# A three-stage decoder layer: the last rotated query block on GpSimd, a new order of stack copies, and the second output projection in pairs of tiles

### Which function is being tuned?

```python
def attention(xq, xkv, Wq, Wk, Wv, rotary):          # bias in the first layer only
    q, k, v = xq @ Wq + bq, xkv @ Wk + bk, xkv @ Wv + bv
    if rotary: q, k = rope(q), rope(k)               # pairs of columns turned by cos and sin
    scores = einsum('bhqd,bhkd->bhqk', heads(q), heads(k)) / sqrt(32)
    return einsum('bhqk,bhkd->bhqd', softmax(scores), heads(v))
x = layernorm(x + attention(x, x, ..., rotary=True) @ W0 + b0)
x = layernorm(x + attention(x, ctx, ..., rotary=False) @ Wo.T)
s = x @ Win + bin_                                    # 64 units, each through 16 inner ones
g = einsum('btmh,mh->btm', relu(s[..., None] * W1 + b1), W2) + b2
x = layernorm(x + g @ Wout + bout)
```

### What was edited?

- The last unit of the first layer, a query block, keeps its shuffle on VectorE, written to a part of prob instead of a PSUM bank; its multiplication by sin, its addition and its low part go to GpSimd. Copies of the second half of the queries wait for it through a semaphore of its own.
- The copies of the first four heads alternate between keys and queries by pair of heads. The first rows of maxima are sent ahead of the first query copy of the second half and of both halves of the next layer's key weights, instead of between those halves.
- The first value products take the high weights of two tiles first and the low weights after them; ScalarE evacuates and rounds in another order, and splits the next key weights behind steps 2, 3, 6 and 7 instead of 0 to 3.
- GpSimd also takes the low part of the bias row, drops waits in its additions, and scales group 0 ahead of the last addition of group 1.
- The end of the second output projection: tiles 0 and 1 get group 2 and then group 3, then tiles 2 and 3 group 2 and then group 3; before, only tile 0 had its group 2 early. The low part of the second half goes to GpSimd. Tile 3's norm there leaves out two small GpSimd operations whose results nobody reads.

```diff
@@ -290,7 +296,7 @@
 
         def rotor(i):
 
-            return (O_ACC, S_ACC)[i % 2]
+            return prob[:, 2, 0] if i == UNITS - 1 else (O_ACC, S_ACC)[i % 2][:, :]
 
 
...
@@ -337,9 +343,11 @@
                 if half and layer == CROSS:
                     sp.wait_ge(unit_split_pool, UNITS - CROSS_DVE)
                 elif layer == CROSS:
-                    sp.wait_ge(unit_split, UNITS + CROSS_DVE)
+                    sp.wait_ge(unit_split, UNITS - 1 + CROSS_DVE)
+                elif half:
+                    sp.wait_ge(last_split, 1)
                 else:
-                    sp.wait_ge(unit_split, KT * half + KT)
+                    sp.wait_ge(unit_split, KT)
                 hi, lo = parts(layer, "q")
                 for a in blocks:
                     slot = 8 * half + 2 * a
...
@@ -389,8 +397,9 @@
             sp.wait_ge(zeros_ready, 1)
             sp.dma_start(bias_ones[98:100, :].bitcast(F32), inv_sum[0:2, 0:P]).then_inc(ones_rows, 16)
 
-            stack_first_keys(SELF, 0, range(2))
-            stack_queries(SELF, 0, range(2))
+            for a in range(2):
+                stack_first_keys(SELF, 0, (a,))
+                stack_queries(SELF, 0, (a,))
             stack_first_keys(SELF, 0, (2,))
             stack_queries(SELF, 0, (2,))
             sp.wait_ge(cos_done, UNITS // 2)
@@ -399,9 +408,9 @@
             stack_first_keys(SELF, 0, range(FIRST, NC))
             stack_queries(SELF, 0, range(FIRST, NC))
             stack_first_keys(SELF, 1, range(1))
+            max_rows(SELF, 0)
             stack_queries(SELF, 1, range(1))
             load_next_keys(0)
-            max_rows(SELF, 0)
             load_next_keys(1)
             stack_first_keys(SELF, 1, range(1, NC))
             stack_queries(SELF, 1, range(1, 2))
@@ -527,7 +536,7 @@
                             pool.wait_ge(s_full, q)
                         pool.tensor_tensor(acc[:, c], p_tile(layer, KT * g)[:, c], p_tile(layer, KT * g + 1)[:, c],
                                            ALU.add).then_inc(acc_added, 1)
-                        if g == ALL_ADDED and c > 1 or g == 1:
+                        if g == ALL_ADDED and c > 1:
 
                             pool.wait_ge(acc_added, acc_count(q, 1, c))
                     if g == ALL_ADDED:
@@ -535,14 +544,14 @@
                         if g == ALL_ADDED:
                             pool.wait_ge(o_scaled, q)
                     for c in range(pool_heads(g)):
+                        if g == 1 and c == pool_heads(g) - 1:
+                            scale_out(layer, 0)
                         pool.wait_ge(g_evac, GI["score", layer, KT * g + 2, c] + 1)
                         pool.wait_ge(acc_added, acc_count(q, 1, c))
                         pool.tensor_tensor(acc[:, c], acc[:, c], p_tile(layer, KT * g + 2)[:, c],
                                            ALU.add).then_inc(acc_added, 1)
-                        if g == ALL_ADDED or g == 1:
+                        if g == ALL_ADDED:
                             pool.wait_ge(acc_added, acc_count(q, 2, c))
-                    if g == 1:
-                        scale_out(layer, 0)
                     between(g)
 
             def ln_scalars(layer, tiles=range(QT)):
...
@@ -557,10 +566,14 @@
 
                         pool.wait_ge(ln_out, ln_count(layer - 1, t))
                     pool.tensor_tensor(ln[:, t, 0:1], mv[:, t, 1:2], eps[:, :], ALU.add).then_inc(ln_small, 1)
-                    pool.tensor_tensor(ln[:, t, 1:2], mv[:, t, 0:1], minus_one[:, :], ALU.mult).then_inc(ln_small, 1)
-                    pool.wait_ge(ln_small, 4 * n + 1)
+                    base, short = small_count(layer, t), layer > SELF and t == QT - 1
+                    if not short:
+                        pool.tensor_tensor(ln[:, t, 1:2], mv[:, t, 0:1], minus_one[:, :], ALU.mult).then_inc(ln_small, 1)
+                    pool.wait_ge(ln_small, base + 1)
                     pool.tensor_tensor(ln[:, t, 2:3], ln[:, t, 0:1], neg_half[:, :], ALU.pow).then_inc(ln_small, 1)
-                    pool.wait_ge(ln_small, 4 * n + 3)
+                    if short:
+                        continue
+                    pool.wait_ge(ln_small, base + 3)
                     pool.tensor_tensor(ln[:, t, 3:4], ln[:, t, 1:2], ln[:, t, 2:3], ALU.mult).then_inc(ln_small, 1)
 
             times_cos(0)
@@ -577,15 +590,26 @@
             times_cos(5)
             split_low("v0", 0, 1)
             times_cos(6)
-            split_low("v0", 1, 3)
+            split_low("v0", 1, 2)
             times_cos(7)
-            split_low("v0", 3, KT)
+            split_low("v0", 2, KT)
+            turned, last = rotor(UNITS - 1), UNITS - 1
+            pool.wait_ge(swapped, UNITS)
+            pool.tensor_tensor(turned, turned, tables[KT - 1][:, 1], ALU.mult).then_inc(last_sin, 1)
+            pool.wait_ge(last_sin, 1)
+            pool.wait_ge(cos_done, UNITS)
+            pool.tensor_tensor(turned, turned, work_of(SELF, last)[1], ALU.add).then_inc(last_turned, 1)
+            pool.wait_ge(part_hi_done, UNITS)
+            pool.tensor_tensor(parts_of(SELF, last)[1], turned, parts_of(SELF, last)[0], ALU.subtract).then_inc(last_split, 1)
             for k in range(KT):
                 pool.wait_ge(o0_hi, k + 1)
                 pool.tensor_tensor(w_lo[SLOT["o0"]][:, k], acc[:, k], w_hi[SLOT["o0"]][:, k],
                                    ALU.subtract).then_inc(o0_lo, 1)
 
             pool.wait_ge(o0_lo, KT)
+            pool.wait_ge(bo_hi, 1)
+            pool.tensor_tensor(o_raw[0:1, :].bitcast(F32R), o_raw[0:1, :], inv_sum[0:1, :],
+                               ALU.subtract).then_inc(bo_lo, 1)
 
             def between_self(g):
                 if g < 2:
@@ -616,6 +640,9 @@
                         pool.tensor_tensor(x_lo[:, t], res[:, t], x_hi[:, t], ALU.subtract).then_inc(res_lo, 1)
 
             attention(CROSS, between_cross)
+            pool.wait_ge(half_hi, 2)
+            pool.tensor_tensor(o_lo[:, NGRP - 1, HALVES[1]], inv_sum[:, HALVES[1]], o_hi[:, NGRP - 1, HALVES[1]],
+                               ALU.subtract).then_inc(half_split, 1)
             ln_scalars(CROSS)
             pool.wait_ge(f_out_in, 16)
             for t in range(QT):
...
@@ -715,6 +752,9 @@
                             for s in q_in[0] + q_in[1]:
                                 act.wait_ge(s, 96)
                             act.wait_ge(q_first_in, 48)
+                        if layer == SELF and n == 1 and c == 0:
+
+                            act.wait_ge(last_split, 1)
                         i = GI["score", layer, n, c]
                         act.wait_ge(g_full, i + 1)
                         if n >= depth(layer):
...
@@ -790,26 +829,27 @@
             split_tile("v0", 0)
             unit(SELF, 6)
             round_unit(5)
-            for k in range(1, KT):
+            split_tile("v0", 1)
+            unit(SELF, 7)
+            for k in range(2, KT):
                 split_tile("v0", k)
-            unit(SELF, 7)
             round_unit(6)
-            round_unit(7)
             value(SELF, 0)
             value(SELF, 1)
+            round_unit(7)
+            value(SELF, 2)
             act.wait_ge(o_raw_in, 16)
             for k in range(KT):
                 act.activation(w_hi[SLOT["o0"]][:, k], acc[:, k], ACT.Identity).then_inc(o0_hi, 1)
             act.wait_ge(bo_in, 16)
             act.wait_ge(ones_rows, 32)
             act.activation(inv_sum[0:1, :].bitcast(F32R), o_raw[0:1, :], ACT.Identity).then_inc(bo_hi, 1)
-            value(SELF, 2)
             value(SELF, 3)
 
             def between_self(n):
 
-                if n < KT:
-                    split_tile("k1", n)
+                if n in (2, 3, 6, 7):
+                    split_tile("k1", n - 2 - 2 * (n > 3))
                 if 11 <= n < 11 + KT:
                     split_tile("ctx", n - 11)
 
...
@@ -1119,23 +1158,17 @@
             for k in range(1, KT):
                 x_low(k)
             block_low("q", 0)
-            for i in range(UNITS):
+            for i in range(UNITS - 1):
                 swap(i)
                 if i >= 1:
                     low_unit(i - 1)
                 times_sin(i)
                 rotated(i)
+            swap(UNITS - 1)
             reduce(SELF, 0, 0)
-            low_unit(UNITS - 1)
+            low_unit(UNITS - 2)
             reduce(SELF, 0, 1)
-            def low_bias(s):
-
-                if s == NC:
-                    dve.wait_ge(bo_hi, 1)
-                    dve.tensor_tensor(o_raw[0:1, :].bitcast(F32R), o_raw[0:1, :], inv_sum[0:1, :],
-                                      ALU.subtract).then_inc(bo_lo, 1)
-
-            lead(SELF, low_bias, 1)
+            lead(SELF, 1)
 
             def between_self(n):
                 if 12 <= n < 12 + KT:
...
@@ -1199,7 +1232,6 @@
             dve.wait_ge(s_read, 2 * NGRP)
             low_half(0)
             inverse_half(1)
-            low_half(1)
             for t in range(QT):
```

(77 more changed lines are left out.)

### What does the profiler show before the change?

One profiled execution on the slowest core, in us unless ns is written; L12 is line 12 of the kernel. 1 busy time (PEld: TensorE's weight loads), 2 busy tenths in 40 slices (PEclk: granted clock), 3 DMA queues, 4 the chain that ended last, 5 costly groups with the idle time before them and its releaser, 6 DMA issues.

```text
span 258.2 us, 3619 instructions; the slowest of 8 cores (253.1 to 258.2 us)
## 1 busy us (share of the span) xinstructions
PE 241.3 (93%) x1200; PEld 149.4 (58%) x1200; DVE 184.3 (71%) x266; ACT 144.9 (56%) x268; POOL 145.2 (56%) x159
## 2 busy tenths in 40 slices
PE   7989979994999999999999999999999998999991
PEld 7868758642444444444887788754444443558850
DVE  2479899962568889865696148878588799367853
ACT  3556644283556668653587235198577675725623
POOL 2099872536809988460078018109999884507254
PEclk9999999998699999999999999999999999999999
DMA  6997899693410040019518459783000000000004
GB/s 143 297 334 250 190 208 272 173 218 91 94 32 1 4 162 3 3 16 354 203 81 195 110 118 206 189 189 97 3 2 3 1 5 0 0 3 3 0 0 162
DMA packets 12266, 28.50 MB, mean 110 GB/s; under 512 B 4437, under 2 KB 4695, under 8 KB 11480
## 3 DMA queue, kind: packets, MB, share of 16 engines
q1 hardware_dynamic: 12248, 28.28, 40.9%
HBM read 14.44 MB, written 1.05 MB: 60 GB/s over the span
## 4 chain that ended last, share of the span: by engine, by line
PE 66%; DVE 12%; POOL 7%; issue 5%; DMA 3%; ACT 3%; SPq 2%; DVEq 0%; ACTq 0%; POOLq 0%
PE g L1432 12%; PE x L1310 10%; PE o_acc L1336 10%; PE g L1270 8%; PE g L1290 6%; PE x L1391 6%; PE s_acc L1352 6%; DMA k_stack<-prob 3%; PE x L1276 3%; DVE acc L1011 2%; SPq L332 2%; POOL w_lo L600 2%; PE x L1549 2%; POOL inv_sum L512 1%; PE x L1536 1%
## 5 line engine op out<-in xcount | busy, mean ns | idle before, releaser
L954 DVE TENSOR_REDUCE neg_max<-x 128x2 f32<-128x1024 f32 x64 | 75.7, 1215 | 18.6 <-PE x L1310 18.5
L736 ACT ACTIVATE prob<-g 128x512 f32<-128x512 f32 x112 | 60.9, 596 | 36.1 <-PE g L1432 31.8
L1432 PE MATMUL g<-q_stack,k_stack 98*128 98x512 f32 x128 | 48.7, 450 | 5.3 <-ACT prob L736 4.0
L1432 PEld LDWEIGHTS g<-q_stack,k_stack 98*128 98x128 f32 x128 | 22.4, 193 | 41.6 <-ACT prob L736 25.2
L1310 PE MATMUL x<-k_stack,q_stack 96*128 96x512 f32 x128 | 39.2, 409 | 0.1
L528 POOL TENSOR_TENSOR acc<-res,prob 128x512 f32<-128x512 f32 x16 | 21.6, 1368 | 18.9 <-PE s_acc L1352 11.8
L528 POOL TENSOR_TENSOR acc<-prob 128x512 f32<-128x512 f32 x16 | 21.6, 1373 | 17.2 <-ACT prob L736 11.6
L1336 PE MATMUL o_acc<-prob,values 128*32 128x512 f32 x224 | 30.7, 620 | 0.2
L1310 PEld LDWEIGHTS x<-k_stack,q_stack 96*128 96x128 f32 x128 | 23.9, 193 | 7.1 <-DVE neg_max L954 1.3
L540 POOL TENSOR_TENSOR acc<-acc,prob 128x512 f32<-128x512 f32 x18 | 24.2, 1359 | 3.0 <-ACT prob L736 2.2
L559 POOL TENSOR_TENSOR ln<-bn_mv,eps 128x1 f32<-128x1 f32 x12 | 3.1, 259 | 31.4 <-DVE bn_mv L1045 31.4
(11 more groups left out here) (186 smaller groups left out, 447.5 us busy)
## 6 DMA issues: line engine op xcount, KB each, us to landing
k_stack<-prob SPq DMA_DIRECT2D x42, 128.0 KB, 2.4
q_stack<-o_hi SPq DMA_DIRECT2D x16, 128.0 KB, 2.7
q_stack<-acc SPq DMA_DIRECT2D x14, 128.0 KB, 2.3
prob<-xT SPq DMA_DIRECT2D x4, 256.0 KB, 5.9
prob<-a_wq SPq DMA_DIRECT2D x4, 256.0 KB, 9.3
acc<-rotary SPq DMA_DIRECT2D x2, 512.0 KB, 8.5
res<-rotary SPq DMA_DIRECT2D x2, 512.0 KB, 11.6
raw<-a_wv SPq DMA_DIRECT2D x1, 1024.0 KB, 10.4
```

Of the source, the lines that this page charges most:

```text
L736: act.activation(p_tile(layer, n)[:, c], G[i % NG][:, :], ACT.Exp, scale=SCALE).then_inc(g_evac, 1)
L954: dve.reduce_max(neg_max[:, a % 2, col:col + 2], X[n % NX][:, :].rearrange("p (t k) -> p t k", t=2), AX.X, negate=True).then_inc(x_done, 1)
L1432: pe.matmul(g_bank(("score", layer, n, c))[:, :], k_stack[0:98, slot, P * kt:P * kt + P], q_stack[0:98, slot, :], start=True, stop=True).t ...
```

### How fast was the old version?

| | |
|---|---|
| time, median of 3 runs | 260.16 us (259.02 to 270.05) |
| the profiled execution's own time | 260.03 us |
| its span on the slowest core (core 2) | 258.2 us |
| spans of all cores | 253.1 to 258.2 us |
| mean granted TensorE clock by core | 0.980 to 0.999 |
| busy share | PE 93%, DVE 71%, ACT 56%, POOL 56% |
| chain of work that ended last | PE 66%, DVE 12%, POOL 7%, issue 5%, DMA 3%, ACT 3%, SPq 2% |

### What did the forecast say?

TensorE was taken to run almost without a gap, its longest gap where the change acts set by the last k_stack copy. Terms +0.3 - 0.4 us, close to zero, gave 259.8 us, range 257.4 to 262.2.

### Did it help?

The edit cost 0.82% of the run time.

| | before | after |
|---|---|---|
| median time | 259.76 us (10 runs) | 261.28 us (10 runs) |
| ratio of the comparison, 95% interval | | 1.0082 [1.0052, 1.0111] |
| spans of the cores in the profiled execution, mean | 255.5 us | 258.5 us |
| slowest core of the profiled execution | 258.2 us | 260.0 us |
| mean granted TensorE clock by core | 0.980 to 0.999 | 0.973 to 0.983 |

The kernel became slower by 0.8%, some 2.1 us, where 259.8 us, no change, was forecast. The ratio compares fast runs alone: two of the ten runs of before, at 270.05 and 273.27 us, fell in a slower state of the chip and are left out of it.

What follows compares the result with a forecast made beforehand.

Steps and rivals of the forecast that it cites:

- ScalarE's wait for the key copies: First layer: ScalarE idles 4.07 us until the last k_stack copy lands, going on at 62.19 us; TensorE goes on 3.69 us late.
- the end of the second layer: Second output projection: pairing fills TensorE's 0.28 us wait, takes 0.43 us of subtraction off VectorE; 0.4 us counted as saved.
- the sooner start: First layer: first maximum about 1.8 us sooner, row maxima issued near 46.3 us instead of 47.72, scores some 2 us sooner.
- the size of the delay: First layer, last k_stack copy: landing at 61.0 to 64.0 us, 1 us sooner to 2 us later, likeliest 0.3 us later.
- the queue would lie empty about as long as before: First layer, copy queue: same bytes must land, with the queue empty for some 3 us, about as long as before.
- the removed waits of GpSimd: GpSimd's additions: dropping their waits was perhaps worth 0.2 us.

### Why was the prediction wrong?

**What was forecast.** 259.8 us, no change: the saving ahead of ScalarE's wait for the key copies would be given back at that wait, the last copy would land between 1 us sooner and 2 us later (likeliest 0.3 us later), and the end of the second layer would save 0.4 us. The time of 261.28 us lies inside the range of 257.4 to 262.2 us, but only because the range was wide: a loss clear of the noise was not forecast.

**The main cause.** The kernel took 1.0082 times as long because its three query copies (0.39 MB) and the first half of the next layer's key weights (0.52 MB) were moved behind the first rows of maxima, ahead of the nine last key copies. These landed at 63.1 us instead of 60.6 in the mean of the cores, and ScalarE, which must not overwrite the key tiles before, waited 6.1 to 9.5 us on all eight cores instead of 0.5 to 4.1 us on seven. The changed kernel with only this order put back took 257.95 us, a ratio of 0.9943 [0.9914, 0.9972], and the kernel before with only this order (and the later splits that it needs) took 265.22 us against 260.98, a ratio of 1.0166 [1.0135, 1.0197].

**The wait was the right one.** The prediction named this wait as what sets the end there, named the copies that now go ahead, and said that the sooner start would be lost at it. The sooner start came as reckoned: the first maximum 2.0 us sooner (1.8 forecast), the rows issued at 46.15 us on the slowest core (46.3 forecast).

**The step that failed is the size of the delay, and its premise.** The prediction said that the same bytes must land and that the queue would lie empty about as long as before, some 3 us, and so put the last key copy likeliest 0.3 us later, 64.0 us at the latest. Measured: 2.5 us later in the mean, and 2.8 us between the slowest cores (64.8 against 62.0 us), where ScalarE went on at 64.98 instead of 62.19 us. The bytes were nearly the same: from 36 us to the landing 5.5 MB instead of 5.4. The empty time was not: taken as the length of that window times one minus the DMA share (the mean busy share of the core's 16 DMA engines), it was 4.3 us in the mean of the cores instead of 2.7, two thirds of the delay; the rest is slower transfer of slightly more bytes. With the order alone moved in the kernel before it was 6.6 us, with the order alone put back in the changed one 1.2 us. It is a reading of means: on the two slowest cores, which had different work in the queue at 36 us, the empty time was nearly the same (4.1 and 4.4 us), and core by core the split is not shown.

In issue times, the last key copy was issued 1.6 us later (56.1 against 54.5 us), although the rows went out 1.7 us sooner: between the two lay 10.1 us instead of 6.8. And it landed 7.0 us after its issue instead of 6.1. The only stand of some 3 us in the lines that the prediction read is SyncE's, which waited for the maxima from 44.9 to 47.7 us on the slowest core of before; but the DMA engines were then still busy with what had been issued (share 1.03 from 46 to 48 us) and ran empty only behind it (0.34 from 48 to 50 us). SyncE standing still is not an empty queue. The SyncE queue of core 5 (timeline), before and after:

```profile
44.09 0.52 SPq L313 DMA_DIRECT2D raw<-c_wk  x1
48.32 1.14 SPq L363 DMA_DIRECT2D q_stack<-neg_rows  x2
```

```profile
39.95 2.17 SPq L338 DMA_DIRECT2D k_stack<-prob  x3
46.03 1.14 SPq L371 DMA_DIRECT2D q_stack<-neg_rows  x2
```

SyncE stands still about as long (3.7 and 3.9 us), but after the change with 0.9 MB less issued ahead of it. The windows of that core (the last two numbers are the DMA share and GB/s) show what follows when the rows are issued: before, the engines are busy up to 48 us and then dip to 0.68 and 0.54; after, they run out just as the rows go out at 46.03 us, and their share is 0.19 in the next 2 us.

```profile
46.00:48.00 2.00, 2.00 (x11) 1.39 (x10) 1.61 (x3) 0.63 (x2) 2.00 (x3) 1.00 1.07 246
48.00:50.00 2.00, 2.00 (x9) 1.39 (x8) 1.99 (x3) 0.00 (x0) 1.07 (x1) 1.00 0.68 178
50.00:52.00 2.00, 2.00 (x10) 1.48 (x9) 2.00 (x3) 0.00 (x0) 0.00 (x0) 1.00 0.54 131
```

```profile
44.00:46.00 2.00, 2.00 (x11) 1.38 (x10) 1.59 (x4) 1.72 (x4) 0.53 (x1) 1.00 0.92 223
46.00:48.00 2.00, 2.00 (x11) 1.55 (x10) 2.00 (x2) 1.47 (x3) 2.00 (x3) 1.00 0.19 49
48.00:50.00 2.00, 2.00 (x9) 1.22 (x7) 2.00 (x3) 1.24 (x3) 2.00 (x3) 1.00 0.76 172
```

**The clock had no term.** The prediction put nothing in its sum for TensorE's clock. TensorE stood idle for 5.2 to 8.6 us, and its granted clock from 60 to 70 us was then 0.52 to 0.66 on all eight cores, that is (1.2 GHz being half of full speed), two thirds of these 10 us or more at the lower of the two levels; before, three cores kept 1.00 there. From ScalarE's going on to the next layer's first projection the cores took 61.1 us in the mean instead of 59.9, and 58.9 to 59.0 where the clock was not lowered. By the Trainium skill's page TensorE: Matmul & The Clock Gate (Part 1: The HAM clock gate), the throttled state is the default and activity releases it; the trace agrees at this wait, with 1.00 kept on all eight cores where 40 calls of small matmuls filled it. It doesn't account for every fall: on a second chip the clock of 120 to 150 us was 0.91 on a core whose TensorE was busy for 29.82 us of the 30. The price is real in its stretch, but it was not won back: with the wait filled by 40 calls the kernel took 1.0143 [1.0092, 1.0193] times as long as before, though these calls also ran past the wait, and with 24 calls 1.0203 [1.0171, 1.0235] on the second chip.

**One core was read for eight.** The 4.07 us of ScalarE's wait in the prediction were those of the slowest core; on the others it was 0.5 to 2.9 us or none. So most cores of the kernel before had less than 3 us to win by closing that wait, and earlier rows alone could win nothing at it; this is inferred from the waits. The rows landed 2.4 us sooner (49.2 instead of 51.6 us), 1.7 us of it by the sooner issue and 0.7 us by a shorter lag, and the first exponential started 2.8 us sooner; all of it was lost at the wait for the key copies.

**The end of the second layer** was right: from the first matmul of the last output products to the first projection of the last layer took 10.67 us instead of 11.14, 0.47 us less where 0.4 were forecast, and the statistics of tile 0 started 0.7 us sooner, as said.

**The sum of the parts.** In the means of the cores: ScalarE goes on 2.3 us later (63.3 against 61.0 us; one core of before was held longer by its scores than by the copies), 1.2 us more from there to the next projection at the lower clock, 0.4 us less from the second layer's first exponential to the end: together 3.1 us, as much as the mean span grew. The slowest cores differ by only 1.7 us (2.8 us at the wait, 0.5 us less behind it in each of the two stretches), since the slowest core of before had already run at the lower clock (0.66). That the removed waits of GpSimd are worth 0.2 us, as the prediction said, was not shown by itself.

**What stays open** is how the empty time divides between the bytes behind the rows and the time that SyncE takes to issue them. With only the queries put ahead of the rows the time was 1.0001 [0.9968, 1.0034] of before, with only the first weight half ahead 0.9988 [0.9955, 1.0022]. Against the kernel with both ahead, the landing counted from the issue of the rows came 1.1 us later with the weights behind, 1.6 us with the queries behind and 3.7 us with both, and the DMA engines were empty for 2.5, 2.1 and 4.3 us instead of 1.2.

### What carries over to other kernels?

In a queue that is issued in program order, a small item that waits for arithmetic divides what goes before it (free, while the queue's issuer would stand still anyway) from what goes behind it (paid at the next wait for the queue); before moving it up, add up what that puts in front of the next item that an engine waits for, and read that wait on every core. A saving ahead of a gate that the queue sets is worth nothing until the gate itself moves, so forecast the landing of its last item from the issue times and the queue's measured lag, and check a balance of bytes against the DMA share: an issuer that stands still says nothing of whether the transfers do.

### What was not expected of the hardware?

- The lag of a tiny DMA depends on what was issued ahead of it: the 8 KB row copies landed 1.7 to 2.0 us after their issue on five of the eight cores of the changed kernel (3.0 to 4.3 us on the others), and 4.6 to 6.2 us after it on all eight with the query copies and 0.5 MB of weights issued just before. The Trainium skill's page DMA: Bandwidth & Descriptors (Queues, rings and completion order) says that each DMA engine consumes its descriptors in ring order; the trace agrees.
- The same issues take SyncE different times: nine key copies took 5.5 to 5.9 us to issue on the cores of the kernel before and 5.8 to 7.2 us on those of the changed kernel, which had issued 1.4 MB between the rows and them, and one of them alone took 2.09 us on core 1 of the latter (most take about 0.6 us). Why is not shown.
- A clock kept up through a gap did not shorten the kernel by what it saved behind the gap: on core 2 of the kernel with 24 calls 2 us saved in the first attention were followed by 3.6 us lost in the second (74.6 against 71.0 us), where TensorE waited 1.68 us for row copies and its clock fell again.
